# A five-layer graph network on one core: the next layer's first loads asked for in the old layer's tail, and the node tile's last add done by GpSimd in the middle layers

## The chip, the cores and the metric

The kernel runs on one core of a Trainium2 chip. The metric is the device time of one execution in microseconds (us), as the median of several runs. The engines are TensorE (PE; PEld is its weight load), VectorE (DVE), ScalarE (ACT), GpSimd (POOL) and SyncE (SP). In the rows, SPq is SP's queue: the moment at which it issues a DMA.

## The reference, cut to what matters

A first graph network gives a node table `x1`. Then five layers of a second one run over it:

```python
for l in range(5):
    h = leaky(x @ W1[l] + b1[l]) @ W2[l] + b2[l]
    e = leaky(edge_attr @ We1[l] + be1[l]) @ We2[l] + be2[l]
    msg = h[src] * e * dot_scale[l]
    agg = segment_sum(msg, dst)              # 25000 edges, 100000 nodes, 64 features
    out = x + agg * res_w[l]
    x = layernorm(out) * ln_g[l] + ln_b[l]
return x1 + x
```

A node that no edge ends at goes through the five layers without any sum, so its result depends on its own row alone. The kernel works those out apart (the node work) and lets the rows with edges overwrite them at the end.

## The kernel before, in words

**Bodies.** The edges of a layer are cut into 25 bodies of 1024 edges. The state of a body is a tile of 128 partitions by 16 rows of 64 numbers: 8 source rows and 8 target rows in each partition. It is kept in DRAM in `st_d`. The five layers are 0 to 4; 1, 2 and 3 are the middle layers and run in a hardware loop.

**What a body needs.** SP loads its old state (`load_state`, L1528, 512 KB, into `ST`, four buffers). GpSimd then looks up the 8 source rows by index with 8 indirect DMAs (`look`, L1592), which overwrite the first half of the same tile. So `look` waits for the state load of its body. PE turns the tile (`turn_src`, L1628) and the rest follows on ACT, PE and DVE, until `apply_src` and `apply_dst` write the new state into `NS` and SP stores it (`store_state`, L1548).

**Node work.** With each body of the layers 0 to 3 goes a tile of 1000 nodes in 125 partitions, for which SP loads `XN` (`load_nodes`, L1532, 250 KB, four buffers; body b uses buffer b mod 4). DVE takes its statistics (`n_stats`, L1967), PE, ACT and DVE do the five norms, DVE writes `ON` (`n_out`, L2012) and adds `XN` to it (`n_add`, L2017), and SP stores it (`store_nodes`, L1552). `n_add` counts the semaphore `row` up. `load_nodes` of a body waits for `row` of the body four before, since it takes over its `XN` buffer.

**What sets the order.** `staged` writes each engine's program as a list of steps, each with a number of bodies by which it is ahead. In iteration c of a middle layer GpSimd does the index copy of body c+4 and the lookups of body c+3. SP does, in this order: load of `E2` (edge values, c+4), `load_nodes` (c+4), `load_state` (c+4), `store_state` (c), `store_nodes` (c). Each engine works its list strictly in order. PE turns body c+2 and DVE does `n_out` and `n_add` of body c. The last two bodies of a layer (23 and 24) have a list of their own, the tail (`closing` for the compute engines, `tails` for SP). The first four state loads of the next layer stand ahead of the tail's stores (`load_ahead`, L1520). A layer's first lookup waits for the landing of all of the old layer's state stores.

Of the kernel before, what the change touches and what calls it, by code (L numbers as in the profile page):

```python
# [6 lines left out]
ALU = mybir.AluOpType  # L7
# [5 lines left out]
F = 64  # L13
HID = 128
EF = 32
L = 5
# [7 lines left out]
BODIES = -(-E // BE)  # L24
# [8 lines left out]
NB = 8  # L33
FULL = N // (P * NB)
TAIL = (N - FULL * P * NB) // NB
CP = 125
CHAIN = CP * NB
# [115 lines left out]
def wait_apart(eng, passed, *waits):  # L153


    for semaphore, value in waits:
        eng.wait_ge(semaphore, value)
    eng.sem_inc(passed, 1)


def over(ap, width):

    g = ap.shape[1]
    return ap.rearrange("p (g o) -> p g o", o=1).to_broadcast([ap.shape[0], g, width])
# [1217 lines left out]
def layers(nc, v):  # L1382
# [5 lines left out]
    x1_d, st_d, st_rows, xd_d, e_d, out = (v[k] for k in ("x1_d", "st_d", "st_rows", "xd_d", "e_d", "out"))  # L1388
# [4 lines left out]
    S2 = 2 * ET  # L1393
    PAIRS = NB // 2
    TERMS = 1 + LEN[STEPS]
    with semaphores(nc, "ly_", clear=False) as sem, ExitStack() as ctx:
        def sb(name, shape, dt=fp32):
            return ctx.enter_context(nc.sbuf_tensor("ly_" + name, shape, dt))
# [4 lines left out]
        E2 = sb("E2", [P, 4, GRP])  # L1403
# [10 lines left out]
        t1 = {k: sb(f"t1_{k}", [P, S2]) for k in ("tw", "df", "m2", "d2", "var", "ln", "rs", "nb")}  # L1414
        t0["st"], t1["st"] = sb("t0_st", [P, S2, 6]), sb("t1_st", [P, S2, 6])

        XN = sb("XN", [CP, 4, NB, F])
        CT = sb("CT", [CP, NB, F])
        tn = {k: sb(f"tn_{k}", [CP, NB]) for k in ("tw", "df", "m2", "d2")}
        tn["st"] = sb("tn_st", [CP, NB, 6])  # L1420
# [11 lines left out]
        ON = sb("ON", [P, 2, NB, F])  # L1432
# [44 lines left out]
        def node_rows(b):  # L1477
            return bass.ds((b.layer * BODIES + b.i) * CHAIN, CHAIN)

        def final_body(b):  # L1480

            return isinstance(b.i, int) and b.i == BODIES - 1

        def once(b):
            return b.value("once", b.layer + 1)

# [9 lines left out]
        @block.sync  # L1496
        def _(sp):
            for k in (*s.values(), *s0.values(), *sl.values(), *sn.values()):
                sp.sem_inc(k, CREDIT)  # L1499

            for k in (*xd_out, *st_out, *on_out):
                sp.sem_inc(k, 16)
            sp.wait_ge(cleared, 1)

            def load_ea(b):
                sp.wait_ge(s["msg"], b.oldest)
                sp.dma_start(E2[:, b.w, :], e_d[bass.ds(b.layer * BODIES + b.i, 1)].rearrange("o p c -> (o p) c")).then_inc(ea_in[b.w], 16)

            def load_ahead(b):

                if not final_body(b):
                    return
                stored = [b.value(("first four", u), b.layer * (16 * ((BODIES + 1 - u) // 2)) + 16 * 3) for u in (0, 1)]
                rows = [b.value(("rows", w), ((b.layer % 2) * BODIES + w) * P) for w in range(4)]
                turned = b.now
                wait_apart(sp, sp_passed, (s["dst_turned"], turned))
                for u in (0, 1):
                    wait_apart(sp, sp_passed, (st_out[u], stored[u]))
                for w in range(4):
                    sp.dma_start(ST[:, w].rearrange("p g f -> p (g f)"), st_d[bass.ds(rows[w], P), :]).then_inc(st_in[w], 16)  # L1520

            def load_state(b):
                if isinstance(b.i, int) and b.i < 4:
                    return
                sp.wait_ge(s["dst_turned"], b.oldest)
                for u in (0, 1):
                    sp.wait_ge(st_out[u], b.value(("stored", u), b.layer * (16 * ((BODIES + 1 - u) // 2)) + 16))
                sp.dma_start(ST[:, b.w].rearrange("p g f -> p (g f)"), st_d[before_rows(b), :]).then_inc(st_in[b.w], 16)  # L1528

            def load_nodes(b):  # L1530
                sp.wait_ge(sn["row"], b.oldest)
                sp.dma_start(XN[:, b.w], x1_d[node_rows(b), :].rearrange("(p g) f -> p g f", g=NB)).then_inc(xn_in[b.w], 16)  # L1532

            def load_targets(b):
                sp.wait_ge(sl["gone"], b.at(2, L - 1))
                sp.dma_start(XD[:, b.u].rearrange("p g f -> p (g f)"), xd_d[bass.ds(b.i * P, P), :]).then_inc(xd_in[b.u], 16)

            def store_first(b):

                sp.wait_ge(s["done"], b.now)  # L1540
                sp.wait_ge(s["src_done"], b.now)
                sp.dma_start(st_d.rearrange("(r a) f -> a r f", r=2)[bass.ds(b.i * P, P)],
                             NS[:, b.u].rearrange("p (o g) f -> p o (g f)", o=1).to_broadcast([P, 2, S2 * F])).then_inc(st_out[b.u], 16)

            def store_state(b):
                sp.wait_ge(s["done"], b.now)
                sp.wait_ge(s["src_done"], b.now)
                sp.dma_start(st_d[state_rows(b), :], NS[:, b.u].rearrange("p g f -> p (g f)")).then_inc(st_out[b.u], 16)  # L1548

            def store_nodes(b):  # L1550
                sp.wait_ge(sn["row"], b.now)
                sp.dma_start(out[node_rows(b), :].rearrange("(p g) f -> p g f", g=NB), ON[0:CP, b.u]).then_inc(on_out[b.u], 16)  # L1552

            def begin(l):
                if isinstance(l, int):

                    for w in range(4):
                        sp.wait_ge(xd_out[w], 16 * ((BODIES + 3 - w) // 4) + 16)

            all_layers(sp, begin,  # L1560
                       [(4, load_ea), (4, load_nodes), (1, load_ahead), (0, store_first), (0, store_nodes)],
                       [(4, load_ea), (4, load_nodes), (4, load_state), (1, load_ahead), (0, store_state), (0, store_nodes)],
                       [(4, load_ea), (4, load_state), (1, load_targets)],
                       tails=[[(1, load_ahead), (0, store), (1, store), (0, store_nodes), (1, store_nodes)] for store in (store_first, store_state)])

        @block.gpsimd
        def _(pool):
# [17 lines left out]
            def look(b):  # L1585
# [5 lines left out]
                for k in range(ET):  # L1591
                    pool.indirect_dma_start(out=ST[:, b.w, k, :], out_offset=None, in_=st_rows,  # L1592
                                            in_offset=bass.IndirectOffsetOnAxis(ap=gi[:, b.w, k:k + 1], axis=0),
                                            bounds_check=2 * ROWS - 1, oob_is_err=False).then_inc(looked[b.w], 16)

            def last_idx(b):
                if isinstance(b.i, int) and b.i == 0:
                    for u in (0, 1):
                        pool.wait_ge(on_out[u], 16 * (L - 1) * ((BODIES + 1 - u) // 2) + 16)
                pool.wait_ge(sl["gone"], b.at(4, L - 1))  # L1600
                nc.gpsimd.tensor_copy(li[:, b.w, :], lasti[:, bass.ds(b.i * ET, ET)]).then_inc(sl["idx"], 1)
# [12 lines left out]
            def begin(l):  # L1614
                pool.wait_ge(weights, 1)

            all_layers(pool, begin, [(4, first_idx), (3, gather_x1)],
                       [(4, idx), (3, look)],
                       [(4, idx), (1, last_idx), (0, scatter), (3, look), (0, scattered_all)])

        @block.tensor
# [247 lines left out]
        def _(dve):  # L1869
# [72 lines left out]
            def norm(G):  # L1942
                def step(b):
                    moments(t1, s, b, G, P, t1["var"][:, 0:G])
                return step
# [18 lines left out]
            def n_stats(b):  # L1964
                dve.wait_ge(xn_in[b.w], b.in4())
                for g in range(NB):
                    last = nc.vector.bn_stats(tn["st"][:, g, :], XN[:, b.w, g, :])  # L1967
                last.then_inc(sn["stats"], 1)

            def n_moments(b):  # L1970
# [1 line left out]

            def n_centre(b):
                dve.wait_ge(sn["in"], b.prev)
                nc.vector.scalar_tensor_tensor(CT[:], over(tn["tw"][:], F), -0.5, XN[:, b.w], ALU.mult, ALU.add).then_inc(sn["centred"], 1)

            def n_cf(b):
                dve.wait_ge(sn["cross"], b.now)
# [3 lines left out]
            def n_red(q):  # L1982
                def step(b):
                    dve.wait_ge(sn[f"sq{q}"], b.now)
                    nc.vector.tensor_reduce(WT[:, b.u, 2 * q:2 * q + 2, :, 0], SQ[:, q % 2].rearrange("p a (l f) -> p a l f", f=F),  # L1985
                                            AX.X, ALU.add).then_inc(sn[f"red{q}"], 1)
                return step
# [26 lines left out]

            def n_add(b):
                dve.wait_ge(sn["out"], b.now)
                nc.vector.tensor_tensor(ON[0:CP, b.u], ON[0:CP, b.u], XN[:, b.w], ALU.add).then_inc(sn["row"], 1)  # L2017

            def begin(l):

# [9 lines left out]

            def order(enter_, entered_):
                return ([(1, n_v(0)), (1, msg), (1, n_cf)] + enter_ + [(1, scan), (1, n_v(1)), (1, join), (1, add_sums)] + entered_ +
                        [(0, n_out), (1, stats_src), (0, n_add), (1, stats_dst), (1, n_v(2)), (1, norm(S2)), (2, n_red(0)),
                         (1, norm_shifts(lambda b: (s["src_done"], b.prev), S2)), (1, n_v(3)), (3, n_stats), (2, n_red(1)), (3, n_moments),
                         (1, n_v(4)), (2, n_red(2)), (3, n_centre), (2, n_red(3))])

# [39 lines left out]
```

## Time and profile before

| | us |
|---|---|
| median of 3 runs | 3665.1 (3663.2 to 3669.7) |
| the profiled execution | 3664.0 |
| its span | 3662.4 |
| DVE busy | 2473.5 (68%) |
| PE busy | 2464.5 (67%) |
| GpSimd busy | 2046.9 (56%) |
| ACT busy | 2001.7 (55%) |

The first 1175 us prepare the edges and work out `x1`; layer 0 runs to about 1775, the middle layers from there to 3092, layer 4 to the end. In a middle layer DVE is busy nine tenths of the time; in layer 4 GpSimd is, at twice 8 indirect DMAs a body. A row of the timeline gives start, duration, engine, line, the operation with its tiles, and in brackets how long the engine was idle before it and what ended that.

### The profile page before, as it was taken

The numbers are of one execution on the slowest core, as the hardware profiler recorded it, in microseconds if no ns is written. First come the engines' busy times: TensorE is split into PE (matmuls) and PEld (weight loads), VectorE is DVE, ScalarE is ACT, GpSimd is POOL, SyncE is SP. The second block draws the span as 40 slices with busy tenths as digits, with TensorE's granted clock in tenths as the row PEclk, the third lists the DMA queues.
The fourth block names the chain that finished last, engine by engine and source line by source line (L and its number), as shares of the span: only waits on it lengthen the run. The fifth ranks groups of instructions, "written<-read, shape, count | busy, mean of one in ns | idle before, by whom it ended". The sixth has DMA issues, their size and how long they took to land.

```text
span 3662.4 us, 56175 instructions
## 1 busy us (share of the span) xinstructions
PE 2464.5 (67%) x11786; PEld 1315.8 (36%) x11786; DVE 2473.5 (68%) x9881; ACT 2001.7 (55%) x5224; POOL 2046.9 (56%) x1992
## 2 busy tenths in 40 slices
PE   3777877848997466666577775777667786444333
PEld 2444444423443233333344443444334443111111
DVE  3666666647776477888599985989769996322322
ACT  0222223215665488888478884788758876222222
POOL 3777777750000777776355534555355553677776
PEclk9988888879998688889799997999879997555555
DMA  7654555527775233333233332333323333111210
GB/s 280 202 123 117 142 122 120 139 55 244 254 253 183 60 120 117 116 119 122 94 123 112 115 120 67 122 120 106 112 77 120 121 108 104 65 58 59 70 50 23
DMA packets 283888, 442.61 MB, mean 121 GB/s; under 512 B 111769, under 2 KB 122365, under 8 KB 281600
## 3 DMA queue, kind: packets, MB, share of 16 engines
q1 hardware_dynamic: 189636, 370.86, 30.4%
q0 software_dynamic: 80000, 36.56, 6.6%
q10 hardware_dynamic: 14096, 33.75, 2.4%
q14 instruction: 137, 1.12, 0.1%
q8 instruction: 19, 0.31, 0.0%
HBM read 267.98 MB, written 198.94 MB: 127 GB/s over the span
## 4 chain that ended last, share of the span: by engine, by line
DVE 22%; PE 16%; ACT 15%; issue 9%; POOL 3%; DMA 2%; DVEq 0%; ACTq 0%; POOLq 0%; SPq 0%
DVE ly_WT L1985 6%; ACT ly_NS L1805 4%; ACT ly_NS L1797 3%; DVE ly_t_st L1939 3%; PE banks L1647 3%; PE banks L1722 2%; DVE ly_tn_st L1967 2%; ACT ly_ST L1784 2%; PE banks L1720 2%; PE bank L1677 2%; POOL ly_ST L1592 2%; DVE ly_WT L2003 2%; PE banks L1654 1%; DMA ly_ST<-st_d,ly_gi 1%; PE banks L1628 1%
## 5 line engine op out<-in xcount | busy, mean ns | idle before, releaser
L1592 POOL DMA_INDIRECT ly_ST<-st_d,ly_gi x800 | 861.0, 1076 | 705.2 <-issue 307.3
L1577 POOL DMA_INDIRECT ly_X<-x_d,ly_gi x400 | 412.9, 1032 | 122.3 <-issue 122.3
L862 POOL DMA_INDIRECT agg_d<-fs_sums,fs_addi x200 | 329.7, 1649 | 158.3 <-issue 89.2
L1985 DVE TENSOR_REDUCE ly_WT<-ly_SQ 125x10 f32<-125x640 f32 x400 | 325.0, 813 | 80.3 <-ACT ly_SQ L1826 80.2
L1647 PE MATMUL banks<-ly_XT,wcur 64*128 64x512 f32 x500 | 178.1, 796 | 227.2 <-ACT ly_XDT L1762 227.0
L1700 PE MATMUL banks<-rhs,ly_TT 64*125 64x320 f32 x1600 | 324.2, 508 | 0.0
L1939 DVE BATCH_NORM_STATS2 ly_t_st<-bank 128x6 f32<-128x64 f32 x1000 | 143.5, 217 | 218.0 <-PE bank L1677 217.4
L1826 ACT ACTIVATE ly_SQ<-banks 125x640 f32<-125x640 f32 x400 | 276.4, 692 | 22.3 <-PE banks L1700 18.9
L1628 PE MATMUL banks<-ident,ly_ST 128*128 128x128 f32 x500 | 102.8, 343 | 240.7 <-DMA ly_ST<-st_d,ly_gi 236.6
L874 POOL DMA_INDIRECT fs_G<-in_x_dram,natd x200 | 211.8, 1059 | 80.9 <-issue 57.0
L1797 ACT ACTIVATE ly_NS<-bank,ly_t_nb,ly_t_rs 128x64 f32<-128x64 f32 x800 | 248.1, 443 | 0.0
L1805 ACT ACTIVATE ly_NS<-bank,ly_t_nb,ly_t_rs 128x64 f32<-128x64 f32 x800 | 245.2, 406 | 1.5 <-DVE ly_t_nb L1892 1.5
L1606 POOL DMA_INDIRECT out_dram<-ly_XD,ly_li x200 | 195.8, 979 | 76.2 <-issue 68.7
L1720 PE MATMUL banks<-wrow,ly_SST 48*125 48x512 f32 x200 | 128.2, 725 | 124.7 <-ACT ly_SST L1849 124.5
L1570 POOL COPY ly_gi<-srci 128x8 int32 (+1 forms) x25 | 5.3, 211 | 362.0 <-SPq L1499 362.0
L1908 DVE SCALAR_TENSOR_TENSOR ly_MSG<-banks,wcur,ly_E 128x512 f32<-128x512 f32 x125 | 93.8, 750 | 164.4 <-PE banks L1656 163.7
L1654 PE MATMUL banks<-ly_XT,wcur 128*128 128x512 f32 x250 | 177.1, 797 | 41.2 <-ACT ly_HB L1767 34.2
L1700 PEld LDWEIGHTS banks<-rhs,ly_TT 64*125 64x125 f32 x1600 | 153.8, 206 | 116.7 <-issue 96.7
L1757 ACT ACTIVATE ly_XT<-banks,wcur 128x512 f32<-128x512 f32 x25 | 19.4, 777 | 311.7 <-PE banks L1628 311.7
L1188 PE MATMUL bank<-eat,wall 64*128 64x512 f32 x150 | 106.7, 799 | 121.8 <-ACT fs_E L916 121.8
L1767 ACT ACTIVATE ly_HB<-banks,wcur 128x1024 f32<-128x1024 f32 x125 | 139.2, 1113 | 81.6 <-PE banks L1647 81.6
L1628 PEld LDWEIGHTS banks<-ident,ly_ST 128*128 128x128 f32 x500 | 78.0, 180 | 280.2 <-DMA ly_ST<-st_d,ly_gi 272.5
(347 smaller groups left out, 6503.2 us busy)
## 6 DMA issues: line engine op xcount, KB each, us to landing
ly_ST<-st_d SPq DMA_DIRECT2D x100, 512.0 KB, 5.6
st_d<-ly_NS SPq DMA_DIRECT2D x75, 512.0 KB, 6.1
e_d<-fs_E SPq DMA_DIRECT2D x125, 256.0 KB
ly_E<-e_d SPq DMA_DIRECT2D x125, 256.0 KB, 7.8
st_d<-ly_NS SPq DMA_DIRECT2D x25, 1024.0 KB, 7.2
agg_d<-flags ACTq DMA_DIRECT2D x16, 1566.5 KB, 32.3
ly_XN<-x_d SPq DMA_DIRECT2D x100, 250.0 KB
out_dram<-ly_ON SPq DMA_DIRECT2D x100, 250.0 KB
```

Of the source, the lines that this page charges most:

```text
L862: pool.indirect_dma_start(out=agg_d, out_offset=bass.IndirectOffsetOnAxis(ap=addi[:, i % 2, h:h + 1], axis=0), in_=sums[:, i % 2, h, :], i ...
L1577: pool.indirect_dma_start(out=X1[:, b.w, k, :], out_offset=None, in_=x1_d, in_offset=bass.IndirectOffsetOnAxis(ap=gi[:, b.w, k:k + 1], axi ...
L1592: pool.indirect_dma_start(out=ST[:, b.w, k, :], out_offset=None, in_=st_rows, in_offset=bass.IndirectOffsetOnAxis(ap=gi[:, b.w, k:k + 1], ...
L1628: last = nc.tensor.transpose(IN[:, k * P:(k + 1) * P], ST[:, b.w, 2 * k:2 * k + 2, :].rearrange("p a f -> p (a f)"), ident[:])
L1647: last = nc.tensor.matmul(PS2[:, a * GRP:(a + 1) * GRP], wcur[a * F:(a + 1) * F, W1_C:W1_C + HID], XT[a * F:(a + 1) * F, b.u, :], start=Tr ...
L1654: nc.tensor.matmul(MLP[:], wcur[:, SH_C:SH_C + HID], XT[:, b.u, :], start=True, stop=False, skip_group_check=True)
L1700: last = nc.tensor.matmul(NODES[q % 2][0:CP, a * GRP:a * GRP + LEAD], TT[a * F:(a + 1) * F, b.w, q * CP:(q + 1) * CP], rhs[a * F:(a + 1) * ...
L1797: last = nc.scalar.activation(NS[:, b.u, ET + g, :], BACK_DST[:, g * F:(g + 1) * F], ACT.Identity, bias=t1["nb"][:, g:g + 1], scale=t1["rs ...
L1805: last = nc.scalar.activation(NS[:, b.u, g, :], BACK_SRC[:, g * F:(g + 1) * F], ACT.Identity, bias=t1["nb"][:, ET + g:ET + g + 1], scale=t ...
L1826: nc.scalar.activation(SQ[:, q % 2], NODES[q % 2][0:CP, :].rearrange("p (a c) -> p a c", a=2)[:, :, 0:LEAD], ACT.Square).then_inc(sn[f"sq{ ...
L1939: last = nc.vector.bn_stats(t1["st"][:, g, :], BACK_DST[:, g * F:(g + 1) * F])
L1985: nc.vector.tensor_reduce(WT[:, b.u, 2 * q:2 * q + 2, :, 0], SQ[:, q % 2].rearrange("p a (l f) -> p a l f", f=F), AX.X, ALU.add).then_inc( ...
```

## The change

Two edits, and what they need.

First, SP's loads of `XN` and `E2` for bodies 0 to 3 of the layers 1 to 4 leave the start of the layer (`load_ea` and `load_nodes` return for them, by `asked`) and move into the tail of the layer before (`load_next`): two bodies' loads after the last two state stores, two more after the store of node tile 23. The loads that go with layer 4 read an `XN` which nobody uses. As `XN` buffer 0 is now refilled while body 24 still needs its own data, body 24 gets a fifth buffer (`xn_slot`).

Second, in the middle layers the node tile's add of bodies 0 to 22 moves from DVE (`n_add`) to GpSimd (`add_nodes`), behind the lookups of body c+3 in iteration c. Bodies 23 and 24, and all of layer 0, keep it on DVE.

```diff
-        XN = sb("XN", [CP, 4, NB, F])
+        XN = sb("XN", [CP, 5, NB, F])
...
+        def xn_slot(b):
+
+            return 4 if final_body(b) else b.w
...
+            def asked(b):
+
+                return isinstance(b.i, int) and b.i < 4 and not (isinstance(b.layer, int) and b.layer == 0)
+
+            def load_next(ws):
+                def step(b):
+                    sp.wait_ge(s["msg"], b.now)
+                    sp.wait_ge(xn_in[b.w], b.in4())
+                    edges = [b.value(("edges", w), (b.layer + 1) * BODIES + w) for w in ws]
+                    nodes = [b.value(("nodes", w), ((b.layer + 1) % (L - 1) * BODIES + w) * CHAIN) for w in ws]
+                    row = [b.at(4 - w) for w in ws]
+                    for k, w in enumerate(ws):
+                        wait_apart(sp, sp_passed, (sn["row"], row[k]))
+                        sp.dma_start(XN[:, w], x1_d[bass.ds(nodes[k], CHAIN), :].rearrange("(p g) f -> p g f", g=NB)).then_inc(xn_in[w], 16)
+                        sp.dma_start(E2[:, w, :], e_d[bass.ds(edges[k], 1)].rearrange("o p c -> (o p) c")).then_inc(ea_in[w], 16)
+                return step
+
             def load_ea(b):
+                if asked(b):
+                    return
                 sp.wait_ge(s["msg"], b.oldest)
...
             def load_nodes(b):
+                if asked(b):
+                    return
                 sp.wait_ge(sn["row"], b.oldest)
-                sp.dma_start(XN[:, b.w], x1_d[node_rows(b), :].rearrange("(p g) f -> p g f", g=NB)).then_inc(xn_in[b.w], 16)
+                sp.dma_start(XN[:, xn_slot(b)], x1_d[node_rows(b), :].rearrange("(p g) f -> p g f", g=NB)).then_inc(xn_in[b.w], 16)
...
-                       tails=[[(1, load_ahead), (0, store), (1, store), (0, store_nodes), (1, store_nodes)] for store in (store_first, store_state)])
+                       tails=[[(1, load_ahead), (0, store), (1, store), (1, load_next((0, 1))), (0, store_nodes), (1, load_next((2, 3))), (1, store_nodes)] for store in (store_first, store_state)])
...
+            def add_nodes(b):
+                if isinstance(b.i, int) and b.i >= BODIES - 2:
+                    return
+                pool.wait_ge(sn["row"], b.prev)
+                pool.wait_ge(sn["out"], b.now)
+                nc.gpsimd.tensor_tensor(ON[0:CP, b.u], ON[0:CP, b.u], XN[:, xn_slot(b)], ALU.add).then_inc(sn["row"], 1)
...
-                       [(4, idx), (3, look)],
+                       [(4, idx), (3, look), (0, add_nodes)],
...
             def n_add(b):
                 dve.wait_ge(sn["out"], b.now)
-                nc.vector.tensor_tensor(ON[0:CP, b.u], ON[0:CP, b.u], XN[:, b.w], ALU.add).then_inc(sn["row"], 1)
+                dve.wait_ge(sn["row"], b.prev)
+                nc.vector.tensor_tensor(ON[0:CP, b.u], ON[0:CP, b.u], XN[:, xn_slot(b)], ALU.add).then_inc(sn["row"], 1)
...
-                        [(0, n_out), (1, stats_src), (0, n_add), (1, stats_dst), (1, n_v(2)), (1, norm(S2)), (2, n_red(0)),
+                        [(0, n_out), (1, stats_src), (1, stats_dst), (1, n_v(2)), (1, norm(S2)), (2, n_red(0)),
```

GpSimd's program in a middle layer, two iterations of the loop. Before (L1583 is the index copy, L1592 the 8 lookups of a body):

```order
L1583 ISA
L1583 COPY ly_gi<-pidx 128x8
L157 ISA x2
L1592 DMA ly_ST<-st_d,ly_gi 128x64 x8
L1582 ISA
```

And with the change (the same two are L1609 and L1618; L1627 is the add):

```order
L1609 ISA
L1609 COPY ly_gi<-pidx 128x8
L157 ISA x2
L1618 DMA ly_ST<-st_d,ly_gi 128x64 x8
L1625 ISA
L1626 REGISTER_ALU
L1627 TENSOR_TENSOR ly_ON<-ly_ON,ly_XN 125x512
L1608 ISA
```

The add stands between the lookups of one body and the index copy of the next.

SP's program in the same loop, with the change; apart from its line numbers this stretch is that of before (L1557 loads `XN`, L1551 the state):

```order
L1529 ISA
L1530 ISA
L1530 DMA ly_E<-e_d 128x512
L1557 ISA
L1557 DMA ly_XN<-x_d 125x512
L1551 ISA
L1551 DMA ly_ST<-st_d 128x1024
L1571 ISA
L1573 ISA
L1573 DMA st_d<-ly_NS 128x1024
```

The state load stands behind the `XN` load, which waits for `row`; nothing moved here, but `row` is now counted by GpSimd.

SP's tail of a middle layer, before (L1548 stores state, L1552 node tiles):

```order
L1548 DMA st_d<-ly_NS 128x1024
L1552 ISA
L1552 DMA out_dram<-ly_ON 125x512 x2
L1490 REGISTER_ALU
L1490 COMPARE_AND_BRANCH
```

And with the change (L1573 and L1577 are those two stores, L1522 loads `XN`, L1523 `E2`):

```order
L1573 DMA st_d<-ly_NS 128x1024
L1516 ISA
L1522 ISA
L1522 DMA ly_XN<-x_d 125x512
L1523 ISA
L1523 DMA ly_E<-e_d 128x512
...
L1577 ISA
L1577 DMA out_dram<-ly_ON 125x512
L1522 ISA
L1522 DMA ly_XN<-x_d 125x512
L1523 ISA
L1523 DMA ly_E<-e_d 128x512
```

Eight loads moved in ahead of the layer's last node store, four of them ahead of both.

## Rows read from the trace of the kernel before

**Rows 1.** Windows: us, then busy of PE, PEld, DVE, ACT, POOL; clock, DMA share, GB/s

```profile
2290.00:2590.00 300.00, 238.14 (x1201) 139.29 (x1202) 272.24 (x1092) 239.72 (x704) 163.68 (x166) 0.93 0.37 118
3150.00:3650.00 500.00, 197.69 (x490) 78.62 (x490) 144.40 (x460) 124.90 (x296) 383.96 (x407) 0.55 0.17 54
```

**Rows 2.** Waits from 2260 to 2600 us: total us, times, longest

```profile
POOL ly_ST L1592 <- DMA ly_ST<-st_d: 93.4, 15, 24.4
```

**Rows 3.** SP's own waits in the same stretch

```profile
SPq L1532 <- DVE ly_ON L2017: 279.3, 21, 22.7
```

**Rows 4.** Timeline, one steady body of a middle layer

```profile
2350.59 0.68 DVE L2017 TENSOR_TENSOR ly_ON<-ly_ON,ly_XN 125x512 f32<-125x512 f32 x1
...
2351.45 0.31 SPq L1532 DMA_DIRECT2D ly_XN<-x_d  x1
...
2352.04 0.35 SPq L1528 DMA_DIRECT2D ly_ST<-st_d  x1
...
2358.78 1.02 POOL L1592 DMA_INDIRECT ly_ST<-st_d,ly_gi  x1 [6.00 <-DMA ly_ST<-st_d]
...
2362.40 1.27 DVE L1914 TENSOR_TENSOR_SCAN ly_AG<-flags,ly_AG,ly_MSG 128x512 f32<-128x512 f32 x1
2362.83 1.66 POOL L1592 DMA_INDIRECT ly_ST<-st_d,ly_gi  x1 [0.30 <-issue]
...
2368.71 1.01 POOL L1592 DMA_INDIRECT ly_ST<-st_d,ly_gi  x1 [0.30 <-issue]
```

**Rows 5.** Timeline, the same two steps for body 0 of layer 1

```profile
1832.05 0.68 DVE L2017 TENSOR_TENSOR ly_ON<-ly_ON,ly_XN 125x512 f32<-125x512 f32 x1
...
1839.52 1.03 POOL L1592 DMA_INDIRECT ly_ST<-st_d,ly_gi  x1 [22.10 <-DMA ly_ST<-st_d]
```

**Rows 6.** Groups by line, 2290 to 2590 us: count, busy us, mean ns, idle before

```profile
L1592 POOL DMA_INDIRECT ly_ST<-st_d,ly_gi x148 | 160.8, 1087 | 136.8 <-DMA ly_ST<-st_d 69.0 <-issue 67.8
L2017 DVE TENSOR_TENSOR ly_ON<-ly_ON,ly_XN 125x512 f32<-125x512 f32 x18 | 12.2, 677 | 0.0
```

**Rows 7.** GpSimd's groups with shapes, whole span

```profile
L1583 POOL COPY ly_gi<-pidx 128x8 int32 x95 | 20.4, 216 | 55.2 <-PE banks L1628 55.0
L398 POOL TENSOR_SCALAR_AFFINE_SELECT flip<-flip 128x128 f32<-128x128 f32 x1 | 0.3, 283 | 0.0
```

**Rows 8.** Timeline: first lookups of layers 1 and 2; in layer 2 of bodies 4 and 24

```profile
1774.70 1.03 POOL L1592 DMA_INDIRECT ly_ST<-st_d,ly_gi  x1 [27.37 <-DMA st_d<-ly_NS]
...
2210.79 1.03 POOL L1592 DMA_INDIRECT ly_ST<-st_d,ly_gi  x1 [25.05 <-DMA st_d<-ly_NS]
...
2278.50 1.03 POOL L1592 DMA_INDIRECT ly_ST<-st_d,ly_gi  x1 [24.37 <-DMA ly_ST<-st_d]
...
2600.32 1.00 POOL L1592 DMA_INDIRECT ly_ST<-st_d,ly_gi  x1 [4.25 <-DMA ly_ST<-st_d]
```

**Rows 9.** Timeline: turn of body 24, then first lookups of layers 3 and 4

```profile
2623.72 0.60 PE L1628 MATMUL banks<-ident,ly_ST 128*128 128x128 f32 x4
...
2651.15 1.02 POOL L1592 DMA_INDIRECT ly_ST<-st_d,ly_gi  x1 [25.74 <-DMA st_d<-ly_NS]
...
3092.44 1.03 POOL L1592 DMA_INDIRECT ly_ST<-st_d,ly_gi  x1 [25.06 <-DMA st_d<-ly_NS]
```

**Rows 10.** Timeline, start of layer 2: weights, first load, statistics, first `n_out`

```profile
2225.45 0.60 DVE L2026 COPY wcur<-wall 128x838 f32 x1 [0.37 <-issue]
...
2226.64 0.29 SPq L1532 DMA_DIRECT2D ly_XN<-x_d  x1
...
2233.94 1.11 DVE L1967 BATCH_NORM_STATS2 ly_tn_st<-ly_XN 125x6 f32<-125x64 f32 x8 [7.90 <-DMA ly_XN<-x_d]
...
2268.53 0.69 DVE L2012 TENSOR_TENSOR ly_ON<-banks,ly_AL 125x512 f32<-125x512 f32 x1 [1.91 <-PE banks L1722]
```

**Rows 11.** Idle time before the statistics of line 1967, whole span: us, times

```profile
  DMA ly_XN<-x_d: 23.1, 3
```

**Rows 12.** Landing of the lookups (min/median/max), 2260 to 2600 us

```profile
DMA to landing us min/median/max: 2.3/2.8/6.6
```

**Rows 13.** Chain that ended last, a piece with `n_add`: start, us

```profile
2367.54 0.49 DVE ly_ON L2017
```

More of the change, by code:

```diff
@@ L1558, in begin @@
                         sp.wait_ge(xd_out[w], 16 * ((BODIES + 3 - w) // 4) + 16)
+                        sp.wait_ge(xn_in[w], (L - 1) * (16 * ((BODIES + 3 - w) // 4)) + 16)
             all_layers(sp, begin,
@@ L1966, in n_stats @@
                 for g in range(NB):
-                    last = nc.vector.bn_stats(tn["st"][:, g, :], XN[:, b.w, g, :])
+                    last = nc.vector.bn_stats(tn["st"][:, g, :], XN[:, xn_slot(b), g, :])
                 last.then_inc(sn["stats"], 1)
@@ L1974, in n_centre @@
                 dve.wait_ge(sn["in"], b.prev)
-                nc.vector.scalar_tensor_tensor(CT[:], over(tn["tw"][:], F), -0.5, XN[:, b.w], ALU.mult, ALU.add).then_inc(sn["centred"], 1)
+                nc.vector.scalar_tensor_tensor(CT[:], over(tn["tw"][:], F), -0.5, XN[:, xn_slot(b)], ALU.mult, ALU.add).then_inc(sn["centred"], 1)
             def n_cf(b):
```

## The prediction

> **What bounds the kernel now.** I began with the busy times of two stretches. In the middle of layer 2 DVE works 272 of 300 us and GpSimd 164; in layer 4 GpSimd works 384 of 500 and DVE 144 [rows 1]. So a middle layer looks bound by DVE, and taking an add from it looks cheap. From the lookup of body 4 to that of body 24 of layer 2 it takes 2600.32 - 2278.50 = 321.8 us for 20 bodies, 16.1 us a body [rows 8]. That is the period to beat.
>
> Busy shares do not tell what waits in a ring, so I read the waits next. GpSimd has spare time, but it is idle in one piece, and what ends it is the landing of the state load: 93.4 us in 15 waits [rows 2]. SP in turn waits for one thing alone, DVE's add of line 2017: 279.3 us in 21 waits [rows 3]. Together they make a chain: the add, then SP's `XN` load, then the state load queued behind it, then the lookups. One body in the timeline shows it: add 2350.59 to 2351.27, `XN` load 2351.45, state load 2352.04, first lookup 2358.78, last lookup from 2368.71 to 2369.72 [rows 4]. Today the chain starts from DVE and ends in GpSimd, which then rests: it is no ring.
>
> **The change part by part.**
>
> *The add on GpSimd closes the ring.* In iteration c GpSimd does the lookups of body c+3 and then the add of body c. Only this add lets SP pass its `XN` load and issue the state load of body c+4, and only its landing lets GpSimd start the lookups of body c+4. Four pieces now stand one behind the other, once per body:
>
> - Eight lookups. Their group has 148 of them at 1.087 us [rows 6], with 0.30 us between two [rows 4]: 8 x 1.087 + 7 x 0.30 = 10.8 us; the body of [rows 4] took 2369.72 - 2358.78 = 10.9, which I take.
> - From the last lookup to the start of the add: 0.2 us, an estimate by the 0.18 us that SP took to follow DVE's add (2351.27 to 2351.45) in [rows 4].
> - The add itself. No row shows GpSimd adding. From below: DVE's own mean of 0.677 us for the same tile [rows 6]. From GpSimd's side: a 128x128 tile with one input took 0.283 us, 8 columns 0.216 [rows 7]. Four times the columns gives 4 x 0.283 = 1.13 us; doubling it for the second input gives 2.26 as the upper end. I take 1.13, since the 0.216 us for 8 columns says that much of 0.283 is a fixed part that is paid once, which makes room for the second input.
> - From the end of the add to the first lookup: 2358.78 - 2351.27 = 7.5 us in [rows 4], and 1839.52 - 1832.73 = 6.8 for body 0 of layer 1 [rows 5]. I take 7.3, nearer to the steady body. Index copies stay hidden in this piece.
>
> Sum: 10.9 + 0.2 + 1.13 + 7.3 = 19.5 us a body, against 16.1 now. Even with an add of no length it would be 18.4, so the ring decides under any price of the add.
>
> *Is there slack that hides it?* In layer 2 the lookups of body 24 begin at 2600.32; with 10.9 us and a landing of 2.8 [rows 12] the data are there at 2614.0, and PE turns them at 2623.72 [rows 9]. So 9.7 us of lead are there, once per layer, not per body: they are used up after three bodies (3.4 us each), and then every engine waits for GpSimd.
>
> *DVE's side.* 69 adds of 0.677 us go, 46.7 us. In the chain that ended last an add holds 0.49 us in one body of four looked at [rows 13]. With GpSimd as the bound this gain is worth nothing in the middle layers; the cover is the ring.
>
> *The early loads.* Before, in layer 2 the weights copy starts at 2225.45, SP asks for `XN` at 2226.64, and the statistics start at 2233.94 after 7.90 us of waiting [rows 10]; the three starts together waited 23.1 us [rows 11]. With the data asked for some 20 us ahead these waits go, and what is late next is the copy of the weights itself. GpSimd's first lookup does not wait for them, nor does it move. But the first add can only follow `n_out` of body 0, and that one comes 7.9 us earlier. So in the ring, too, the gain is kept, once per layer. The eight loads stand behind the last state stores in SP's queue and ahead of a node store on which nothing hangs in layers 1 to 3; I cost them at nothing, covered by the idle DMA engines of the tail, and if not, by one landing of the first lookups. In layer 4 no engine waits for the first `E2`.
>
> *Sum for layer 2*, from first lookup to the next layer's first lookup:
>
> - to the end of `n_out` of body 0: 2269.22 - 2210.79 = 58.4, less 7.9: 50.5 [rows 8, 10]
> - add and chain to the lookups of body 4: 0.1 + 1.13 + 7.3 = 8.6
> - 20 periods of 19.5: 390
> - lookups of body 24 and landing: 10.9 + 2.8 = 13.7 [rows 6, 12]
> - from that turn to the next first lookup: 2651.15 - 2623.72 = 27.4 [rows 9]
>
> That is 490.2, against 2651.15 - 2210.79 = 440.4 now: 49.8 us more. The three layers together take 3092.44 - 1774.70 = 1317.7 now, all three alike within some us [rows 8, 9], so 3 x 49.8 = 149 us. The profiled execution took 3664.0 us, 1.1 less than the median of 3665.1; 3664 + 150 = **3814 us**.
>
> *A rule that speaks against the change.* The trace shows that GpSimd can be held up by DVE: a lookup issued at 2362.83 took 1.66 us instead of 1.00 while a scan with SBUF inputs ran on DVE from 2362.40 to 2363.67 [rows 4]. The Trainium skill's page "SBUF — State Buffer" (section "SBUF: two separate sides") says that DVE and GpSimd share one pair of SBUF ports as an exclusive lock, held for a whole instruction, when a DVE instruction has two SBUF inputs and GpSimd reads SBUF. By that the add, too, could stand behind such an instruction. The row agrees with a hold-up. In this kernel the longest of them is the scan's 1.27 us, so at worst the period would be 20.8 instead of 19.5, 3 x 20 x 1.27 = 76 us more: about 3890. I do not take it, since the add falls in the time just before a new body's data arrive, when DVE has run dry.
>
> **The rivals.**
>
> *The ring is not binding; faster.* If the state load did not have to wait for the add (say SP were ahead by a body), both edits would pay: 23.1 us from the starts, and from the adds between 69 x 0.49 / 4 = 8 us and all 46.7. That gives 3594 to 3633, about 3615. For it: DVE's busy share. Against it: SP's only wait is for that add [rows 3], and its state load is 0.6 us behind the load that waits. It decides if the period of the ring is under 16.1, for which the 7.3 and the 10.9 would have to shrink by 2.3 us even with an add of no length. 7 in 100. Something between, within 0.2% of before, would be an accident: 3 in 100.
>
> *The add is held by DVE, or costs its upper end.* As worked out: 3880 to 3900. 12 in 100.
>
> *TensorE's clock falls as PE idles more.* PE works 238 us in 300 at a granted clock of 0.93, 198 in 500 at 0.55 [rows 1]. A body's PE work is 238 x 16.1 / 300 = 12.8 us at 0.93. It would fill 19.5 us at a clock of 12.8 x 0.93 / 19.5 = 0.61. If the clock fell to 0.55, a body would need 21.6 us: 60 x 2.1 = 126 us more, 3940. Against it: PE would still be busy 61% of the time, nearer to the middle layers than to layer 4. 5 in 100.
>
> *The ring, as forecast:* 73 in 100.
>
> **How the numbers follow.** A us of the period is 60 us in the result. From below: an add of 0.68 (-27 us), a chain of 6.8 (-30), lookups without one that is held up, 8 x 1.0 + 7 x 0.30 = 10.1 (-48); two of the three together give about 3750. From above: an add of 2.26 (+68), or one held by DVE (+76): 3890. That range leaves out the faster rival, the accident and the clock, about 15 in 100. This kernel's runs tell a difference from 0.2% on. Faster by more: 0.07; within: 0.03; slower: 0.90.
>
> **What would show each step.** In the profile of the changed kernel the lookups' first row of successive bodies in a middle layer should be some 19.5 us apart, and PE's turn should follow each group by 3 us. SP should wait for the GpSimd add and for nothing else. The add should show near 1.1 us. The three waits of line 1967 for `XN` at the layers' starts should be gone. DVE's busy share in the middle of a layer should fall from 91% to some 72%. The prediction is wrong if the period stays near 16 us, which would mean that SP can issue the state load without GpSimd's add; or if it is 21 or more, where the add's own row and TensorE's clock tell which rival it was.

## The result and the profile after

| | before | with the change |
|---|---|---|
| median, us | 3667.0 (3663.2 to 3669.7, 4 runs) | 3810.4 (3803.9 to 3815.6, 4 runs) |
| ratio, with its 95% interval | | 1.0391 (1.0371 to 1.0411) |
| span of the profiled execution | 3662.4 | 3802.3 |

The change makes the kernel 3.9% slower, 143 us by the medians and 140 by the spans. The forecast was 3814. The times of the changed kernel are 12 us apart, and the profiled execution is the fastest of them, 3803.9 us.

The windows of the changed kernel, for the middle of layer 2 and for layer 4 (columns as in [rows 1]):

```profile
2330.00:2700.00 370.00, 280.19 (x1295) 161.42 (x1296) 287.88 (x1154) 257.27 (x755) 189.89 (x189) 0.84 0.31 98
3300.00:3780.00 480.00, 193.90 (x478) 76.21 (x478) 141.90 (x450) 124.15 (x295) 370.53 (x390) 0.56 0.17 54
```

DVE is busy 78% of the middle of the layer, where it was 91% [rows 1]; no engine is near full. That is what a ring looks like from outside: each piece of it waits for the one before, and no engine fills the time. The mean granted clock fell from 0.93 to 0.84. Layer 4 is as it was, with GpSimd busy 77% of the window before and after.

SP's own waits from 2330 to 2700 us, which answer to [rows 3]:

```profile
SPq L1557 <- POOL ly_ON L1627: 306.9, 19, 18.0
```

And the waits of the engines from 2480 to 2700 us (engine, line, waited for: us, times, longest):

```profile
POOL ly_ST L1618 <- DMA ly_ST<-st_d: 58.4, 8, 7.9
DVE ly_t_st L1972 <- PE bank L1710: 54.4, 12, 5.2
...
PE banks L1661 <- DMA ly_ST<-st_d,ly_gi: 38.0, 12, 4.0
```

SP waits for GpSimd's add and for nothing else, GpSimd for the state load, and PE, behind the ring, for the lookups. One turn of it in the timeline, in the second half of layer 2:

```profile
2604.99 1.04 POOL L1618 DMA_INDIRECT ly_ST<-st_d,ly_gi  x1 [6.96 <-DMA ly_ST<-st_d]
...
2614.25 1.00 POOL L1618 DMA_INDIRECT ly_ST<-st_d,ly_gi  x1 [0.30 <-issue]
2615.27 1.27 POOL L1627 TENSOR_TENSOR ly_ON<-ly_ON,ly_XN 125x512 f32<-125x512 f32 x1
...
2616.66 1.11 PE L1661 MATMUL banks<-ident,ly_ST 128*128 128x128 f32 x4 [1.87 <-DMA ly_ST<-st_d,ly_gi]
2616.71 0.31 SPq L1557 DMA_DIRECT2D ly_XN<-x_d  x1
2617.61 0.34 SPq L1551 DMA_DIRECT2D ly_ST<-st_d  x1
...
2624.58 1.04 POOL L1618 DMA_INDIRECT ly_ST<-st_d,ly_gi  x1 [7.91 <-DMA ly_ST<-st_d]
```

Lookups from 2604.99 to 2615.25, add to 2616.54, `XN` load and state load issued, next lookups at 2624.58: 19.6 us. PE turns the body 1.4 us after its last lookup. From body 4 on the add began right behind the last lookup in every body, so GpSimd never waited for `n_out` there.

The rows of layer 2 that answer to [rows 8, 9, 10]: its first lookup, the first add, the lookups of bodies 4 and 24, the turn of body 24, the next layer's first lookup.

```profile
2257.03 1.04 POOL L1618 DMA_INDIRECT ly_ST<-st_d,ly_gi  x1 [25.78 <-DMA st_d<-ly_NS]
...
2307.38 1.28 POOL L1627 TENSOR_TENSOR ly_ON<-ly_ON,ly_XN 125x512 f32<-125x512 f32 x1 [7.27 <-DVE ly_ON L2045]
...
2315.64 1.04 POOL L1618 DMA_INDIRECT ly_ST<-st_d,ly_gi  x1 [6.84 <-DMA ly_ST<-st_d]
...
2704.18 1.01 POOL L1618 DMA_INDIRECT ly_ST<-st_d,ly_gi  x1 [8.13 <-DMA ly_ST<-st_d]
...
2717.26 1.11 PE L1661 MATMUL banks<-ident,ly_ST 128*128 128x128 f32 x4 [5.30 <-DMA ly_ST<-st_d,ly_gi]
...
2744.44 1.04 POOL L1618 DMA_INDIRECT ly_ST<-st_d,ly_gi  x1 [25.45 <-DMA st_d<-ly_NS]
```

The other two layers' ends, from the same view:

```profile
1776.63 1.03 POOL L1618 DMA_INDIRECT ly_ST<-st_d,ly_gi  x1 [27.23 <-DMA st_d<-ly_NS]
...
3230.17 1.04 POOL L1618 DMA_INDIRECT ly_ST<-st_d,ly_gi  x1 [25.61 <-DMA st_d<-ly_NS]
```

The three middle layers took 3230.17 - 1776.63 = 1453.5 us against 1317.7 [rows 8, 9]: 136 of the 140 us. The statistics of line 2000 (1967 before) no longer have any idle time in front of them; the 23.1 us of [rows 11] are gone.

A second effect was not in my sum. In the timeline, DVE and GpSimd, an iteration early in layer 2:

```profile
2379.99 0.28 DVE L2036 TENSOR_TENSOR ly_WT<-ly_SV,ly_CF 125x72 f32<-125x72 f32 x1
...
2383.07 1.98 DVE L2036 TENSOR_TENSOR ly_WT<-ly_SV,ly_CF 125x112 f32<-125x112 f32 x1
2383.64 1.28 POOL L1627 TENSOR_TENSOR ly_ON<-ly_ON,ly_XN 125x512 f32<-125x512 f32 x1
2385.09 0.28 DVE L2038 TENSOR_REDUCE ly_RV<-ly_WT 125x8 f32<-125x120 f32 x1
```

The DVE product of two SBUF tiles, 0.28 us elsewhere, took 1.98 us and ended at 2385.05, just behind the end of GpSimd's add at 2384.92. The add holds up DVE. I call a DVE instruction held when it took over 0.25 us more than the median of its kind. In the three middle layers of the changed kernel 27 are, all of them beside an add, for 38 us in all. In the kernel before, where GpSimd adds nothing there, none is.

### The profile page after: what moved, and what is told of

It reads as the page before. It is cut to its first block and busy times, and to the rows that moved or that the text cites. A ratio compares the mean times of both kernels' runs of the same rounds, so it can differ in the third digit from the quotient of the medians.

```text
span 3802.3 us, 56359 instructions
## 1 busy us (share of the span) xinstructions
PE 2557.7 (67%) x11786; PEld 1363.0 (36%) x11786; DVE 2468.9 (65%) x9812; ACT 2005.9 (53%) x5224; POOL 2129.0 (56%) x2061
## 5 line engine op out<-in xcount | busy, mean ns | idle before, releaser
L1618 POOL DMA_INDIRECT ly_ST<-st_d,ly_gi x800 | 850.3, 1063 | 784.6 <-DMA ly_ST<-st_d 344.2
L1733 PE MATMUL banks<-rhs,ly_TT 64*125 64x320 f32 x1600 | 360.8, 557 | 0.0
L1661 PE MATMUL banks<-ident,ly_ST 128*128 128x128 f32 x500 | 115.4, 374 | 357.3 <-DMA ly_ST<-st_d,ly_gi 353.0
L1733 PEld LDWEIGHTS banks<-rhs,ly_TT 64*125 64x125 f32 x1600 | 168.3, 228 | 131.9 <-issue 117.1
L1790 ACT ACTIVATE ly_XT<-banks,wcur 128x512 f32<-128x512 f32 x25 | 19.4, 777 | 315.2 <-PE banks L1661 315.2
```

What stands on the lines that cost most here:

```text
L1661: last = nc.tensor.transpose(IN[:, k * P:(k + 1) * P], ST[:, b.w, 2 * k:2 * k + 2, :].rearrange("p a f -> p (a f)"), ident[:])
L1733: last = nc.tensor.matmul(NODES[q % 2][0:CP, a * GRP:a * GRP + LEAD], TT[a * F:(a + 1) * F, b.w, q * CP:(q + 1) * CP], rhs[a * F:(a + 1) * ...
```

## The experiments

Each was timed against the kernel before on one chip; ratios carry their 95% interval. The kernel before took 3667.9 us beside the first four runs (early loads alone, GpSimd add alone, SP's order, second add), 3664.3 beside the last three (the spare add at another place, and the two repeats), and 3663.1 beside the others. The add's share and the loads' share were taken apart first, then the ring was opened. Last, the lock, as I call the hold-up of one engine by the other, was looked at by itself.

### The early loads alone

```diff
-                       [(4, idx), (3, look), (0, add_nodes)],
+                       [(4, idx), (3, look)],
...
-                        [(0, n_out), (1, stats_src), (1, stats_dst), (1, n_v(2)), (1, norm(S2)), (2, n_red(0)),
+                        [(0, n_out), (1, stats_src), (0, n_add), (1, stats_dst), (1, n_v(2)), (1, norm(S2)), (2, n_red(0)),
```

> The early loads alone, the add back on DVE in every layer. My theory: the three waits at the starts of the layers 1 to 3 (23.1 us together before) go, and nothing else changes: 3667 - 23 = 3644 us, range 3638 to 3652. Rival: the eight loads are moved in behind the last state stores and take their bandwidth, so the first lookup of a layer starts later and gives the gain back: 3660 to 3675, with more than 27 us from the last body's turn to the next layer's first lookup.

Measured: 3643.6 us (3639.3 to 3645.4), ratio 0.9934 (0.9917 to 0.9951). The 23.1 us of waiting are worth 24 us. The rival's time did not come. Its sign did, but small: from the last body's turn to the next layer's first lookup it takes 27.7, 28.1 and 27.0 us at the ends of the layers 1 to 3, against 26.7, 27.4 and 26.4 before. So the eight loads may cost up to 1 us a layer.

### The GpSimd add alone

The kernel before with `add_nodes` in GpSimd's list of the middle layers and `n_add` out of DVE's, as in the change.

> The GpSimd add alone, loads where they were. My theory: the ring holds for 20 bodies of three layers and the start of a layer is in front of it, so the 23 us of the starts are lost once more: 3810 + 23 = 3833 us, range 3826 to 3842; period of the lookups 19.4 us as in the changed kernel. Rival: with GpSimd as the bound the starts are hidden behind its lookups and the early loads bring nothing in the changed kernel: 3810 us.

Measured: 3832.8 us (3831.0 to 3835.4), ratio 1.0451 (1.0434 to 1.0468). So the add costs 165 us by itself, and the early loads give back 22.4 us even where the ring is the bound. The period of the lookups was 19.45 us (19.4 forecast). The start of a layer is in front of the ring, not beside it.

### The ring opened by SP's order

```diff
-                       [(4, load_ea), (4, load_nodes), (4, load_state), (1, load_ahead), (0, store_state), (0, store_nodes)],
+                       [(4, load_ea), (4, load_state), (4, load_nodes), (1, load_ahead), (0, store_state), (0, store_nodes)],
```

> The changed kernel with SP's state load moved ahead of its XN load, so that it no longer stands behind the wait for GpSimd's add. My theory of the ring: it opens, the lookups run ahead and the period is set by DVE and PE again. Two values for it: (a) if the add costs the other engines nothing, 16.1 us a body less what DVE saves, and the whole takes 3594 to 3640 us; (b) if the add holds up DVE instructions with two SBUF inputs, of which the changed kernel's trace shows one of 1.98 us instead of 0.28 beside an add of 1.28 us, the period is near the 17.3 us at which PE turned the bodies 4 to 11 of layer 2 there, before their lead was used up: 3667 - 23 + 3 x 21 x 1.1 = 3710 us, range 3670 to 3725. Rival: the slowdown comes from GpSimd's extra work itself or from the lock alone, and not from the order of SP's loads: then the period stays above 19 us and the time near 3810.

Measured: 3642.0 us (3637.3 to 3647.8), ratio 0.9931 (0.9910 to 0.9951). Swapping two loads in one queue gives back 168 us, with the same add on the same engine. The rival that blamed GpSimd's work itself is wrong. Neither of my two values held, though: not 3710, and the median is 2 us above the upper end of (a). The rows show why the lock does not bite here. GpSimd in this run:

```profile
2365.10 0.99 POOL L1618 DMA_INDIRECT ly_ST<-st_d,ly_gi  x1 [0.30 <-issue]
2370.39 1.26 POOL L1627 TENSOR_TENSOR ly_ON<-ly_ON,ly_XN 125x512 f32<-125x512 f32 x1 [4.30 <-DVE ly_ON L2045]
...
2372.12 1.03 POOL L1618 DMA_INDIRECT ly_ST<-st_d,ly_gi  x1 [0.33 <-issue]
```

and DVE at the same time:

```profile
2370.36 1.15 DVE L1967 BATCH_NORM_STATS2 ly_t_st<-bank 128x6 f32<-128x64 f32 x8
```

With the lookups no longer late, GpSimd arrives early and waits for `n_out`. The add then always falls beside DVE's statistics of a PSUM bank: all 69 adds met nothing else on DVE, and none of these statistics was held.

So this run opened the ring and took away the lock as well. That the ring is what set the time shows in the changed kernel's own trace. In its layer 2 the last held DVE instruction is this scan, and body 12 is looked up behind it:

```profile
2457.70 2.89 DVE L1947 TENSOR_TENSOR_SCAN ly_AG<-flags,ly_AG,ly_MSG 128x512 f32<-128x512 f32 x1
...
2467.28 1.04 POOL L1618 DMA_INDIRECT ly_ST<-st_d,ly_gi  x1 [6.71 <-DMA ly_ST<-st_d]
```

The twelve periods from there to the lookups of body 24 (2704.18) took 19.7 us each, with no DVE instruction held.

### The same order of loads with the add on DVE

The early loads alone, with the swap of the experiment before.

> Early loads, add on DVE, and SP's state load ahead of its XN load. A control for the run with the changed kernel's add and this order. Theory: with the add on DVE there is no ring to open, so the order of the two loads is worth nothing: 3644 us (3638 to 3650). Rival: the order itself brings some us, and then what the GpSimd add costs or gives in that run is the difference to this one.

Measured: 3642.9 us (3641.6 to 3643.9), ratio 0.9948 (0.9932 to 0.9965). The swap is worth nothing where there is no ring. In the experiment before it was all of the difference.

### A second add in the ring

```diff
                 pool.wait_ge(sn["out"], b.now)
+                nc.gpsimd.tensor_tensor(v["means"][0:CP, 0:NB * F].rearrange("p (g f) -> p g f", g=NB), v["rstds"][0:CP, 0:NB * F].rearrange("p (g f) -> p g f", g=NB), v["rstds"][0:CP, 0:NB * F].rearrange("p (g f) -> p g f", g=NB), ALU.add)
```

> The changed kernel with a second GpSimd add of the same size (into a tile that nobody reads) in front of the real one. My theory: the add lies in the ring with its full length, so each period grows by 1.28 us: 60 to 63 bodies x 1.28 = 77 to 81 us more than the changed kernel, 3888 us (3880 to 3896). Rival: GpSimd has 7 us of idle time a body and the add's length is hidden in it: no change from 3810.

Measured: 3856.0 us (3854.2 to 3864.9), ratio 1.0523 (1.0502 to 1.0544): 46 us more than the changed kernel, clearly not hidden, but not the 77 I wrote down. GpSimd's groups by line from 2330 to 2700 us (count, busy us, mean ns, idle before), in this run:

```profile
L1618 POOL DMA_INDIRECT ly_ST<-st_d,ly_gi x147 | 149.3, 1016 | 174.1 <-DMA ly_ST<-st_d 98.1 <-issue 75.7 <-PE banks L1662 0.3
L1628 POOL TENSOR_TENSOR ly_ON<-ly_ON,ly_XN 125x512 f32<-125x512 f32 x19 | 24.1, 1270 | 0.0
L1627 POOL TENSOR_TENSOR means<-rstds 125x512 f32<-125x512 f32 x18 | 18.9, 1050 | 0.4
```

and in the changed kernel:

```profile
L1618 POOL DMA_INDIRECT ly_ST<-st_d,ly_gi x152 | 161.8, 1064 | 178.4 <-DMA ly_ST<-st_d 100.9 <-issue 77.2 <-PE banks L1661 0.3
```

The second add, which reads one tile twice, took 1.05 us, not 1.28. In this window the lookups took 1.016 us each instead of 1.064. Over the bodies 4 to 24 of all three layers the difference is smaller: eight lookups took 10.52 us instead of 10.71, with 30 of 504 lookups over 1.2 us instead of 45 (26 instead of 33 of them beside a DVE scan). From the last lookup to the end of the real add it took 2.29 us instead of 1.30, and from there to the next lookups 7.40 instead of 7.34. That is 0.99 - 0.19 + 0.06 = 0.86 us: the period went from 19.33 to 20.19 us, and 60 x 0.86 = 52 us, near the 46 by the medians and the 50.5 by the spans. The add is in the ring with its length, and I took the wrong length for it.

### A GpSimd add beside the ring

The early loads alone, plus the spare add of the experiment before at the place of `add_nodes`, counted on a semaphore of its own. DVE does the real add and SP waits for that.

> Early loads, the real add on DVE as in the early loads alone, and in the middle layers a second add of the same size on GpSimd behind the lookups, into a tile that nobody reads, on which SP does not wait. There is no ring, only the add's other effects. Theory of the lock: where the GpSimd add falls, a DVE instruction with two SBUF inputs stands for up to its 1.05 us; DVE is the busiest engine, so the period grows from 16.1 by 0.3 to 1.0 us, 60 x that: 3662 to 3705 us. Rival: DVE has the slack to take it: 3644 us, the same as the early loads alone.

Measured: 3702.6 us (3698.5 to 3707.2), ratio 1.0117 (1.0098 to 1.0135), 59 us above the early loads alone, without any ring. A piece of its timeline:

```profile
2361.74 1.52 DVE L1915 TENSOR_TENSOR ly_t_tw<-ly_t_st 128x16 f32<-128x16 f32 x1
...
2362.16 1.04 POOL L1627 TENSOR_TENSOR means<-rstds 125x512 f32<-125x512 f32 x1
...
2363.18 0.20 DVE L1916 TENSOR_TENSOR ly_t_df<-ly_t_st 128x16 f32<-128x16 f32 x1
...
2363.99 0.31 ACT L190 ACTIVATE ly_t_ln<-ly_t_var,epsc 128x16 f32<-128x16 f32 x1 [1.68 <-DVE ly_t_var L1921]
```

A DVE instruction of 0.18 us took 1.52 and ended with the GpSimd add. It is on the way to the norm of the body, where ACT waits 1.68 us. 53 DVE instructions were held, all beside an add, for 50 us in all; in the early loads alone none was. 59 us over 69 adds is 0.86 us each.

### The same spare add at another place

```diff
-                       [(4, idx), (3, look), (0, add_nodes)],
+                       [(4, idx), (0, add_nodes), (3, look)],
```

> The kernel with the spare GpSimd add beside DVE's real one (it took 3702.6 us), with the spare add moved ahead of the lookups, to the moment when n_out is done. There DVE takes statistics of a PSUM bank, with one input and none from SBUF. GpSimd does the same work as in that run. Theory of the lock: the add meets no DVE instruction with two SBUF inputs except the real add, which follows 1.15 us of statistics: most of the 59 us go, 3640 to 3655 us. Rival: the cost is GpSimd's own extra 1.05 us a body, wherever it stands: 3700 us again.

Measured: 3646.0 us (3643.2 to 3649.3), ratio 0.9946 (0.9933 to 0.9959). The same 69 spare adds on the same engine, and most of the 59 us are gone: 2 are left against the first run of the early loads, 5 against the one on the same chip (further down). None of the DVE instructions was held. So the cost was neither GpSimd's time nor its work, but which DVE instruction it met. DVE and GpSimd there:

```profile
2374.19 1.15 DVE L1967 BATCH_NORM_STATS2 ly_t_st<-bank 128x6 f32<-128x64 f32 x8
2374.28 1.03 POOL L1627 TENSOR_TENSOR means<-rstds 125x512 f32<-125x512 f32 x1 [5.13 <-DVE ly_ON L2045]
2375.26 0.67 DVE L2051 TENSOR_TENSOR ly_ON<-ly_ON,ly_XN 125x512 f32<-125x512 f32 x1
```

### The real add ahead of the lookups

The changed kernel with the swap of the last diff, by which GpSimd adds before it looks up. It was run twice; the second time on one chip with the early loads alone.

> The changed kernel with GpSimd's add put ahead of the lookups of its iteration instead of behind them. The state load then is asked for right after DVE's n_out, runs beside the 10.7 us of lookups, and the ring of lookups, add and load is open. What is late next: these lookups now wait for n_out of their iteration, so the last of them lands 1.3 + 10.5 + 2.8 = 15 us after n_out, and PE wants them some 17 us after it. Theory: 2 us of slack hold, 3642 us (3636 to 3655). Rival: the slack is not there in the bodies in which a lookup is held up, and the time is 3660 to 3700. If the ring were not the cause of the slowdown, it would stay at 3810.

Measured: 3638.6 us (3626.0 to 3641.0), ratio 0.9930 (0.9904 to 0.9957). The slack held: in layer 2, from body 3 on, the eight lookups of a body end 3.7 to 5.6 us before PE turns it, of which some 1.4 us are the landing. In one body of layer 3 it was 1.4, which leaves nothing. No DVE instruction was held. This version and the one with SP's order changed are both 0.7% faster than the kernel before, and well faster than the changed one.

> The early loads alone once more, on the same chip as the next run, as the mark for it: 3643 us, within 4 us.

Measured: 3640.6 us (3636.8 to 3648.6), ratio 0.9937 (0.9922 to 0.9953).

> The changed kernel with the GpSimd add ahead of the lookups once more, to tell whether taking 0.68 us a body from DVE is worth anything once neither ring nor lock costs. Theory: it is not, since DVE then waits longer for the turned target rows; equal to the early loads alone within 0.15% (5 us). Rival: some bodies have that add on the path (one in four in the chain shown of before), which would give 60 x 0.49 / 4 = 7 us.

Measured: 3637.8 us (3630.3 to 3641.8), ratio 0.9927 (0.9914 to 0.9941). That is 2.8 us below its mark, with intervals that overlap: whether the offload is worth nothing, 3 us or the rival's 7 stays open; it is not worth 47.

### The add left out on DVE

In the early loads alone, DVE's add of bodies 0 to 22 of the middle layers was cut to one element a partition, so this kernel leaves the rest of that sum out:

```diff
+            def n_mark(b):
+                dve.wait_ge(sn["out"], b.now)
+                nc.vector.tensor_tensor(ON[0:CP, b.u, 0:1, 0:1], ON[0:CP, b.u, 0:1, 0:1], XN[:, xn_slot(b), 0:1, 0:1], ALU.add).then_inc(sn["row"], 1)
```

> Early loads alone, and in the middle layers DVE does only one element a partition of the add of bodies 0 to 22: the add is left out of the computation there, so the time shows what it costs on DVE. Theory: the add fills a wait for PE's turned target rows, so taking it away moves the wait and brings nothing: 3644 us, within 3 us of the early loads alone. Rival: DVE is the bound at 91% busy and gives back its 0.6 us a body: 3644 - 60 x 0.6 = 3608 us.

Measured: 3636.5 us (3629.9 to 3640.6), ratio 0.9926 (0.9905 to 0.9947), against 0.9934 for the early loads alone. The median is 7 us below those, not within 3 as I had written, though the intervals overlap; it is far from the 36 us of the rival. Waits from 2290 to 2590 us, here:

```profile
DVE ly_t_st L1972 <- PE bank L1710: 19.0, 19, 1.3
```

and with the add in its place (the early loads alone):

```profile
DVE ly_t_st L1972 <- PE bank L1710: 8.0, 14, 0.8
```

DVE's wait for the turned target rows grows by 11.0 us in 300, about 0.6 us a body, which is the add's length. So the add stood in a gap in most bodies.

## Why the prediction was right, and where it was not

**The ring.** Right, and shown: opening it in either of two ways, with the add still on GpSimd, takes the time from 3810 to 3642 and 3639; an add in it lengthens it; and it holds its period where no DVE instruction is held. The period was forecast at 19.5 and measured at 19.33 (mean of 60). Its pieces: lookups 10.7 (10.9 forecast), from lookups through the add 1.30 (0.2 + 1.13; the add took 1.28 and began at once), from the add to the lookups 7.34 (7.3). That 1.13 came so near was in part luck. If 0.216 us of the 0.283 are a fixed part, as I argued, the same rows give about 0.216 + 4 x 0.067 = 0.48 us for one input, less than DVE's own 0.68.

**The sum for layer 2.** To the start of the first add 50.35 us (50.5); to the lookups of body 4 8.3 (8.6); 20 periods 388.5 (390); lookups and landing 13.1 (13.7); to the next layer 27.2 (27.4). Together 487.4 against 490.2. The landing was mis-sized: the 2.8 us of [rows 12] count from a lookup's issue, and I added them behind its end; 1.4 us was what PE waited there. Three times 2.8 us is 8.4. Taking layer 2 for all three added 5: layer 1 took 480.4 us and layer 3 485.7, which is 44.3 and 44.4 more than before, where layer 2 took 47.1 more. That makes 136 us where the sum said 149. Some 4 us outside the middle layers, before layer 1 and in layer 4, made up part of it. The median came within 4 us of the forecast, but the sum is about the profiled executions, and there it was 10 us too long (3803.9 against 3814). That the median lies nearer is luck: the profiled run was the fastest of four.

**The early loads.** Right, and also that the ring does not swallow them: 24 us alone, 22 with the ring, 23.1 forecast.

**The lead.** Wrong. "They are used up after three bodies (3.4 us each)" rested on engines that run at 16.1 us a body until GpSimd is late, and on a lead of 9.7 us. In layer 2 the lookups of body 4 ended 14.5 us before PE turned that body, 13.1 us of lead behind a landing of 1.4. It took until body 12 for the distance to fall to the 1.3 us at which PE waits. PE's turns of the bodies 4 and 11:

```profile
2340.50 0.60 PE L1661 MATMUL banks<-ident,ly_ST 128*128 128x128 f32 x4
...
2461.71 1.06 PE L1661 MATMUL banks<-ident,ly_ST 128*128 128x128 f32 x4
```

That is 17.3 us a body over seven bodies, and 8.6 us more than seven at 16.1. In this stretch GpSimd's adds held six DVE instructions (the 1.98 us row above is one), for 9.0 us in all. From body 12 on none was held. The sizes agree, though no run took this apart. It changed nothing in the sum, since only GpSimd's ring counts for the end.

**The lock, as a rival.** I priced it the wrong way round. I asked what DVE does to the add and said that the add falls where DVE has run dry. The add always took 1.27 to 1.29 us, so that half is right. So is that the add falls where DVE has run dry, once the ring has used up the lead. What I left out is that the add holds DVE: it does so while the lead lasts, and wherever it falls beside DVE's work. By the Trainium skill's "SBUF — State Buffer" (section "SBUF: two separate sides"), a DVE instruction with two SBUF inputs and a GpSimd instruction that reads SBUF share a pair of ports as an exclusive lock, and whichever starts first has it for its whole instruction. The runs agree that the add keeps DVE out, with 1.98 us instead of 0.28, 1.52 instead of 0.18, and some 55 us that come and go with the place of the add. In the rows, though, a held DVE instruction can begin up to 0.7 us ahead of the add.

**The faster rival.** It was right that the ring might be opened, and its price was wrong: "both edits would pay", 3594 to 3633. Opened, the kernel takes 3639 to 3642, which is what the early loads alone bring. The 46.7 us of adds on DVE are worth a few us or none (3 in the repeat, 7 where the add was left out, both with intervals that overlap), because they fill a wait for PE.

**DVE's busy share.** Forecast 72%, measured 78% from 2330 to 2700 us. That window has the bodies at 17.3 us in it, with their held instructions, which count as busy. Where the ring alone sets the pace, DVE is busy 156.35 of 220 us, 71%:

```profile
2480.00:2700.00 220.00, 163.86 (x730) 93.93 (x731) 156.35 (x652) 143.60 (x420) 112.30 (x111) 0.80 0.31 96
```

**TensorE's clock.** It did fall, to a mean of 0.84 over the whole window and 0.80 in this last one. It stayed well over the 0.61 at which it would have decided.

## What to carry to other kernels

Before moving a step to an idle engine, follow who counts on its semaphore, through every in-order queue, back to the same engine: if the step stands behind work that its own result releases, the idle time of that engine is not slack but the rest of a ring. Here even an add of no length would cost about 2 us a body, by an estimate from the measured pieces (19.33 - 1.28 = 18.05, against 16.1). Put a step that somebody waits for ahead of long work that has slack, and loads that wait for less ahead of loads that wait for more. And read the stretch just behind an instruction before counting on its time: a busy share of 91% with a gap behind the add made 47 us of work worth little or nothing.

## What the runs showed of the hardware that I had not expected

A DVE instruction with two SBUF inputs that meets a GpSimd add is not done before the add is, however small it is. An instruction of 125x8 elements took 1.96 us beside the two adds of the second-add run, where 0.16 is usual. The profile counts this as busy time of DVE, not as a wait:

```profile
2408.30 1.05 POOL L1627 TENSOR_TENSOR means<-rstds 125x512 f32<-125x512 f32 x1
2408.65 1.96 DVE L1916 TENSOR_TENSOR ly_tn_tw<-ly_tn_st 125x8 f32<-125x8 f32 x1
...
2409.29 1.27 POOL L1628 TENSOR_TENSOR ly_ON<-ly_ON,ly_XN 125x512 f32<-125x512 f32 x1
```

It ended at 2410.61, behind the second add's 2410.56. Beside DVE's statistics of a PSUM bank the same adds left the rows of those statistics at their usual 1.15 us, and the kernel within 6 us of the one without them, with intervals that overlap. On GpSimd itself an add of 125x512 took 1.26 to 1.29 us with two different inputs and 1.03 to 1.06 us with the same tile given twice; DVE's takes 0.68.
